# Resolving the expert gates inside the attention windows instead of after the first hidden layer

**Trace summary.** One profiled execution on the slowest core, in us unless ns is written; L12 is line 12 of the kernel. 1 busy time (PEld: TensorE's weight loads), 2 busy tenths in 40 slices (PEclk: granted clock), 3 DMA queues, 4 the chain that ended last, 5 costly groups with the idle time before them and its releaser, 6 DMA issues.

```text
span 4548.7 us, 48678 instructions; the slowest of 8 cores (4530.5 to 4548.7 us)
## 1 busy us (share of the span) xinstructions
PE 4108.7 (90%) x19776; PEld 1914.7 (42%) x19776; DVE 1143.0 (25%) x1978; ACT 902.9 (20%) x1417; POOL 76.6 (2%) x92
## 2 busy tenths in 40 slices
PE   5865555749999999999999999999999999999995
PEld 3333333414444444444444444444444444444442
DVE  1016666251111111111111111111111111111116
ACT  1224444301111111111111111111111111111111
POOL 0000000000000000000000000000000000000000
PEclk9885555769999999999999999999999999999997
DMA  6652000012222222222222222222222222222211
GB/s 113 101 83 52 19 19 19 1 19 38 38 38 37 38 38 37 38 38 37 40 43 44 42 37 38 38 38 38 37 38 38 37 38 37 38 38 40 43 30 74
DMA packets 97484, 187.27 MB, mean 41 GB/s; under 512 B 3426, under 2 KB 24290, under 8 KB 97258
## 3 DMA queue, kind: packets, MB, share of 16 engines
q0 software_dynamic: 89616, 157.36, 20.5%
q1 hardware_dynamic: 7650, 26.81, 1.7%
HBM read 333.12 MB, written 8.39 MB: 75 GB/s over the span
## 4 chain that ended last, share of the span: by engine, by line
PE 86%; DVE 6%; issue 3%; DMA 2%; ACT 1%; DVEq 1%; ACTq 0%; POOLq 0%; SPq 0%
PE ps_y L151 39%; PE ps_h L151 39%; PE ps_qk L151 4%; PE ps_sc L151 2%; PE ps_pt L151 2%; DMA W1g<-wqkv 2%; DVE stats L401 1%; ACT probs_u L409 1%; DVEq L157 1%; DVE attn_sb L479 1%; DMA W2g<-wqkv 0%; DVE xpre L494 0%; DVE y_acc L797 0%; DVE outb L865 0%; DVE probsT L437 0%
## 5 line engine op out<-in xcount | busy, mean ns | idle before, releaser
L151 PE MATMUL ps_y<-W2g,hpr 128*128 128x512 bf16 x8192 | 1783.5, 380 | 0.4 <-DVE y_acc L797 0.4
L151 PE MATMUL ps_h<-x1T,W1g 128*128 128x512 bf16 x8192 | 1775.6, 379 | 0.0
L924 DVE SCALAR_TENSOR_TENSOR y_acc<-ps_y,wgt,y_acc 128x1024 f32<-128x1024 f32 x512 | 657.3, 1284 | 2810.7 <-PE ps_y L151 2810.1
L151 PEld LDWEIGHTS ps_y<-W2g,hpr 128*128 128x128 bf16 x8192 | 803.3, 98 | 971.9 <-issue 12.5
L151 PEld LDWEIGHTS ps_h<-x1T,W1g 128*128 128x128 bf16 x8192 | 802.1, 98 | 968.0 <-issue 3.0
L898 ACT ACTIVATE hpr<-ps_h,b1T 128x1024 bf16<-128x1024 f32 x512 | 569.9, 1113 | 2848.6 <-PE ps_h L151 2848.5
L151 PE MATMUL ps_sc<-k_b,q_b 64*128 64x384 bf16 x256 | 122.9, 481 | 197.3 <-ACT probs_u L409 195.2
L409 ACT ACTIVATE probs_u<-ps_sc,stats 128x384 bf16<-128x384 f32 x256 | 149.4, 584 | 229.5 <-DVE stats L469 221.3
L151 PE MATMUL ps_qk<-xT_S,W1g 128*128 128x512 bf16 (+3 forms) x640 | 140.0, 389 | 48.1 <-DMA W1g<-wqkv 41.6
L401 DVE TENSOR_REDUCE stats<-ps_sc 128x1 f32<-128x384 f32 x256 | 138.9, 546 | 3.9 <-issue 1.0
L151 PE MATMUL ps_pt<-I_b,probs_u 128*128 128x128 bf16 x768 | 128.5, 305 | 1.2 <-ACT probs_u L409 1.2
(11 more groups left out here) (90 smaller groups left out, 675.4 us busy)
## 6 DMA issues: line engine op xcount, KB each, us to landing
W1g<-w POOLq DMA_DIRECT2D x32, 2048.0 KB, 14.9
W2g<-w POOLq DMA_DIRECT2D x32, 2048.0 KB, 14.6
W1g<-wqkv POOLq DMA_DIRECT2D x20, 1024.0 KB, 11.2
xch_q<-xh SPq DMA_DIRECT2D x18, 512.0 KB
xch<-xh SPq DMA_DIRECT2D x16, 512.0 KB
out<-outb SPq DMA_DIRECT2D x16, 512.0 KB, 2.6
W2g<-wqkv POOLq DMA_DIRECT2D x1, 2048.0 KB, 21.7
mask_s<-maskl SPq DMA_DIRECT2D x1, 192.0 KB
```

The costliest lines, as they stand in the source:

```text
L151: lambda t: t.matmul(_d, _l, _r, start=_s, stop=_e))(dst, lhsT, rhs, start, stop)
L924: ev = DV((lambda _tq, _pp, _e: lambda v: v.scalar_tensor_tensor(out=y_acc[:, _tq, :], in0=ps_y[_pp][:], scalar=wgt[:, _tq, _e:_e + 1], in ...
```

**Old kernel.**

| what | value |
|---|---|
| timed runs | 4546.9 and 5138.31 us |
| profiled execution | 4550.35 us |
| its span (slowest core) | 4548.7 us |
| spans of the eight cores | 4530.5 to 4548.7 us |
| PE (TensorE matmul) busy | 4108.7 us, 90% of the span |
| DVE (VectorE) busy | 1143.0 us, 25% |
| ACT (ScalarE) busy | 902.9 us, 20% |
| chain that ended last | PE 86%, DVE 6%, issue 3%, DMA 2% |

**Task.**

```python
x = _layernorm(x + windowed_attention(x, w_qkv))       # 16 heads of 64, windows of 128, 3 windows of keys
gate_probs = softmax(x @ Wg + bg)                      # 8 experts
topk_probs, topk_idx = top_k(gate_probs, 2)
weights = onehot(topk_idx) * topk_probs / sum(topk_probs)
h = gelu(einsum('bsd,edf->bsef', x, W1) + b1)          # all 8 experts, d_ff 4096
y = einsum('bsef,efd->bsed', h, W2) + b2
x = _layernorm(x + einsum('bsed,bse->bsd', y, weights))
```

**Patch.** The gating matmuls of a chunk, its exponential and its resolve become five more pieces (p5 to p9) behind the four that transpose x1, so that a chunk is finished inside the window loop, one piece per step. They use the same bank as the transposes (ps_tm), and the first piece of the next chunk waits for the end of the resolve. Chunks 14 and 15, which have no window steps behind them, run their nine pieces one after the other at the end. The transpose of the gate weights and the start of y_acc with b2 are issued ahead of unit 0. The separate gating block, with two sets of scratch columns, is gone, and the waits on single chunks' weights go with it.

```diff
@@ gen_tail_mm_pieces
+                    if state["wtail"] is not None:
+                        w_.append((s_dv, state["wtail"]))
+                    if state["ug"] is not None:
+                        w_.append((s_ac, state["ug"]))
...
+        def p5():
+            MM(ps_tm[:, 0:8], ones_f[:], bg_s[:], start=True, stop=False,
+               waits=[(s_dv, tm["cast2"]), (s_x, v_bg), (s_dv, v_ones)])
+            gmm = None
+            for dc in range(8):
+                gmm = MM(ps_tm[:, 0:8], x1T[:, dc, 128 * j:128 * (j + 1)], wg_b[:, dc, :],
+                         start=False, stop=(dc == 7),
+                         waits=[(s_w, g_wg)], inc=(s_mm if dc == 7 else None))
+            tm["gmm"] = gmm
+
+        def p6():
...
+            nmg = DV(lambda v: v.reduce_max(out=stc(C_NMG), in_=ps_tm[:, 0:8],
+                                            axis=AX.X, negate=True),
+                     waits=ngw, inc=s_dv, drain=False)
+            state["ug"] = AC(lambda s: s.activation(out=U8, in_=ps_tm[:, 0:8],
+                                                    func=AF.Exp, bias=stc(C_NMG)),
...
+        def p7():
+            DV(lambda v: v.reduce_max(out=stc(C_M2G), in_=U8, axis=AX.X), waits=[(s_ac, state["ug"])])
+            DV(lambda v: v.tensor_scalar(out=G8A, in0=U8, scalar1=stc(C_M2G), scalar2=None, op0=ALU.is_ge))
+            DV(lambda v: v.scalar_tensor_tensor(out=G8B, in0=G8A, scalar=-1e30, in1=U8,
+                                                op0=ALU.mult, op1=ALU.add))
+
+        def p8():
+            DV(lambda v: v.reduce_max(out=stc(C_M2G), in_=G8B, axis=AX.X))
+            DV(lambda v: v.tensor_scalar(out=G8A, in0=U8, scalar1=stc(C_M2G), scalar2=None, op0=ALU.is_ge))
+
+        def p9():
+            DV(lambda v: v.scalar_tensor_tensor(out=G8B, in0=U8, scalar=1.0, in1=G8A,
+                                                op0=ALU.mult, op1=ALU.mult, accum_out=stc(C_SSG)))
+            DV(lambda v: v.reciprocal(out=stc(C_RIG), in_=stc(C_SSG)))
+            state["wtail"] = DV((lambda _j: lambda v: v.tensor_scalar(
+                out=wgt[:, _j, :], in0=G8B, scalar1=stc(C_RIG), scalar2=None, op0=ALU.mult))(j),
+                inc=s_dv)
...
+        return [p1, p2, p3, p4, p5, p6, p7, p8, p9]
@@ end of the windows
-    while pend_tmpiece:
-        pend_tmpiece.pop(0)()
+        plan_tail_mm(pend_tailmm.pop(0))
@@ ahead of unit 0: the gating matmuls of all chunks go, the start of y_acc comes
-    for tq in range(NCH):
...
-        MM(ps_y[0][:, 8 * tq:8 * tq + 8], ones_f[:], bg_s[:],
-           start=(tq == 0), stop=False, waits=w_)
...
+    for i in range(NCH):
+        g = i // 8
+        cw = alias_w + ([(s_mm, wtmm)] if wtmm is not None else [])
+        cp = DV((lambda _i: lambda v: v.tensor_copy(out=wb8[:], in_=wgt[:, _i, :]))(i),
+                waits=cw, inc=s_dv, drain=False)
...
+        ev = DV((lambda _i, _pp: lambda v: v.tensor_copy(out=y_acc[:, _i, :], in_=ps_y[_pp][:]))(i, pp),
+                waits=[(s_mm, gend)], inc=s_dv)
@@ unit loop, between the hidden layer and the output product
-        if u == 0:
-            emit_gating_resolve()
-            emit_wt_yinit()
```

More of the change, by code:

```diff
@@ L574, in p2 @@
         def p2():
-            cast = DV((lambda _j: lambda v: v.tensor_copy(
+            tm["cast1"] = DV((lambda _j: lambda v: v.tensor_copy(
                 out=x1T[:, 0:4, 128 * _j:128 * (_j + 1)], in_=ps_tm[:, 0:512]))(j),
                 waits=[(s_mm, tm["mm1"])], inc=s_dv, drain=False)
-            bk_tm.release = [(s_dv, cast)]
-            x1cast_v[(j, 0)] = cast
         def p3():
@@ L585, in p3 @@
                 if q4 == 0:
-                    w_ += bk_tm.rw()
+                    w_.append((s_dv, tm["cast1"]))
                 mm = MM(ps_tm[:, 128 * q4:128 * q4 + 128],
@@ L594, in p4 @@
         def p4():
-            cast = DV((lambda _j: lambda v: v.tensor_copy(
+            tm["cast2"] = DV((lambda _j: lambda v: v.tensor_copy(
                 out=x1T[:, 4:8, 128 * _j:128 * (_j + 1)], in_=ps_tm[:, 0:512]))(j),
                 waits=[(s_mm, tm["mm2"])], inc=s_dv, drain=False)
-            bk_tm.release = [(s_dv, cast)]
-            x1cast_v[(j, 1)] = cast
-        return [p1, p2, p3, p4]
+        def p5():
[7 more added lines that the diff above has]
+            tm["gmm"] = gmm
@@ new lines, in p6 @@
+        def p6():
+            ngw = [(s_mm, tm["gmm"])]
+            if state["ug"] is not None:
+                ngw.append((s_ac, state["ug"]))
+            nmg = DV(lambda v: v.reduce_max(out=stc(C_NMG), in_=ps_tm[:, 0:8],
[3 more added lines that the diff above has]
+                                                    func=AF.Exp, bias=stc(C_NMG)),
+                             waits=[(s_dv, nmg)] + ([(s_x, state["dbg_u"])] if state["dbg_u"] is not None else []),
+                             inc=s_ac)
+            bk_tm.release = [(s_dv, nmg), (s_ac, state["ug"])]
@@ new lines, in p9 @@
+        def p9():
[5 more added lines that the diff above has]
+                inc=s_dv)
+            if debug:
+                state["dbg_u"] = SY((lambda _j: lambda e: e.dma_start(
+                    out=d_u[128 * _j:128 * (_j + 1), :], in_=U8))(j),
+                    waits=[(s_dv, state["wtail"])], inc=s_x)
@@ L603, in build_nc, with plan_tail_mm @@
+        return [p1, p2, p3, p4, p5, p6, p7, p8, p9]
+    def plan_tail_mm(j, bt=None):
+        for pc in gen_tail_mm_pieces(j):
+            pc()
     avg_by_wh = {}
-    x1cast_v = {}
     x1ap_v = {}
@@ L684, in build_nc @@
         pend_work.pop(0)[1]()
-    while pend_tailmm:
-        pend_tmpiece += gen_tail_mm_pieces(pend_tailmm.pop(0))
+    while pend_tmpiece:
+        pend_tmpiece.pop(0)()
     pend_tailmm += [NCH - 2, NCH - 1]
     while pend_tailmm:
-        pend_tmpiece += gen_tail_mm_pieces(pend_tailmm.pop(0))
-    while pend_tmpiece:
-        pend_tmpiece.pop(0)()
+        plan_tail_mm(pend_tailmm.pop(0))
     win_mm_end = p.val[s_mm]
@@ L704, in build_nc @@
     wb8 = sb(stk_D, "wb8", [128, NEXP], BF16)
-    d_init = [(s_dv, win_dv_end), (s_ac, win_ac_end)]
+    win_dv_late = max(evac_v[(NCH - 1, 15)], x1ap_v[NCH - 1])
+    d_init = [(s_dv, win_dv_late), (s_ac, win_ac_end)]
     ps_h = [psum(stk_D, f"ps_h{i}", [128, 1024]) for i in range(2)]
@@ L709, in build_nc @@
     bk_y = [Bank(t[:], d_init) for t in ps_y]
-    alias_w = [(s_mm, win_mm_end), (s_dv, win_dv_end), (s_ac, win_ac_end), (s_x, p.val[s_x])]
+    alias_w = [(s_mm, win_mm_end), (s_dv, win_dv_late), (s_ac, win_ac_end), (s_x, p.val[s_x])]
     wld = {}
@@ new lines, in build_nc @@
+    wtmm = None
+    prev_cp = None
+    for i in range(NCH):
[3 more added lines that the diff above has]
+                waits=cw, inc=s_dv, drain=False)
+        w_ = [(s_dv, cp)] + bk_y[g].rw()
+        wtmm = MM(ps_y[g][0:NEXP, 128 * (i % 8):128 * (i % 8) + 128], wb8[:], I_b[:],
+                  start=(i % 4 == 0), stop=(i % 4 == 3), waits=w_, inc=s_mm)
+    wt_ev = None
@@ new lines, in build_nc @@
+    for g in range(2):
+        wt_ev = DV((lambda _g: lambda v: v.tensor_copy(out=wT_b[:, 1024 * _g:1024 * (_g + 1)],
+                                                       in_=ps_y[_g][0:NEXP, :]))(g),
+                   waits=[(s_mm, wtmm)], inc=s_dv, drain=False)
+    for i in range(NCH):
+        pp = i % 2
+        gend = None
+        for dh in range(2):
+            w_ = [(s_dv, wt_ev), (s_w, g_b2)] + (bk_y[pp].rw() if dh == 0 else [])
+            gend = MM(ps_y[pp][:, 512 * dh:512 * (dh + 1)], wT_b[:, 128 * i:128 * (i + 1)],
+                      b2_b[:, 512 * dh:512 * (dh + 1)],
+                      start=True, stop=True, waits=w_, inc=(s_mm if dh == 1 else None))
+        ev = DV((lambda _i, _pp: lambda v: v.tensor_copy(out=y_acc[:, _i, :], in_=ps_y[_pp][:]))(i, pp),
+                waits=[(s_mm, gend)], inc=s_dv)
+        bk_y[pp].release = [(s_dv, ev)]
@@ L926, in build_nc @@
                 in1=y_acc[:, _tq, :], op0=ALU.mult, op1=ALU.add))(tq, pp, e),
-                waits=[(s_mm, gend), (s_dv, wtail_v[tq])], inc=s_dv)
+                waits=[(s_mm, gend)], inc=s_dv)
             bk_y[pp].release = [(s_dv, ev)]
@@ L944, in build_nc @@
             SY((lambda _i: lambda e: e.dma_start(out=d_w[128 * _i:128 * (_i + 1), :], in_=wgt[:, _i, :]))(i),
-               waits=[(s_dv, y_done)], inc=s_x)
+               inc=s_x)
     for i in range(9, NCH):
```

**Effect.**

| | before | after |
|---|---|---|
| undisturbed timed runs | 4543.3 to 4549.0 us | 4506.6 to 4515.0 us |
| profiled execution | 4550.35 us | 4507.79 us |
| its span | 4548.7 us | 4506.2 us |
| spans of the eight cores | 4530.5 to 4548.7 us | 4496.2 to 4506.2 us |

A forecast was written before the change was run, and what follows sets the result against it. TensorE was taken to bound the feed-forward part except around unit 0, and a loop of short VectorE, ScalarE and TensorE steps the windows. Saving 56 us less 31 us gives 25 us, from 4546.9 to 4522 us, range 4498 to 4546.

The forecast's parts named there:

- A net saving of 25 us: Whole kernel: 56 us saved around unit 0 less 31 us paid in the windows, from 4546.9 to 4522 us.
- The terms around unit 0: Around unit 0: the TensorE wait, the gating matmuls and the output matmuls together save 56 us.
- The 47.9 us: Behind unit 0's hidden layer: TensorE's idle time, with gating exponentials queued behind Gelus, leaves the path entirely.
- the 13.2 us of gating matmuls: Behind the windows: about 8 us remain because chunks 14 and 15 still resolve serially; 5 us saved.
- The output matmuls of unit 0: Behind unit 0's hidden layer: following busy work instead of idle time, they take 55.3 instead of 57.3 us; 2 saved.
- the 1.2 us for the last eviction of the y_acc start: Ahead of unit 0's output matmuls: this eviction, moved ahead of the hidden layer, no longer holds TensorE for 1.2 us.
- The price in the windows: Attention windows: fourteen chunks resolve there, 2.2 us of each counted as exposed, 31 us in all.
- The rule behind it: Window loop: work put ahead of the score maximum lengthens the loop, work behind it hides; longest VectorE idle time 1.33 us.
- The other side: Windows hide nothing: 3.8 us per chunk plus 0.7 us of waiting, 63 us, 4554 us; over 2% slower given chance 0.03.

**Why the prediction was right, and which term was off.**

**The main cause.** The change saves time because TensorE no longer waits 47.9 us behind unit 0's hidden layer for the gate weights. Fourteen of the sixteen chunks are resolved while the attention windows run, and the windows pay only 20.2 us for it: 428.8 us from the first to the last xpre before, 449.1 after. Merely issuing the whole resolve ahead of unit 0, outside the windows, moved the wait to another place (45.8 us) and took 4538.8 to 4545.2 us, some 5 us less than before. So the order alone gives little; what counts is that the resolve runs while TensorE has other work.

**The direction and the size of the saving.** A net saving of 25 us was forecast, 4522 us; the ratio is 0.9924, about 34 us, and the runs took 4506.6 to 4515.0 us, inside the stated range of 4498 to 4546. The mechanism was as forecast: a wait around unit 0 goes, a smaller price in the windows comes.

**The terms around unit 0.** They were put at 56 us and measured 54.5. The 47.9 us went. Of the 13.2 us of gating matmuls 5 were to be saved; from the last xpre to the end of the gating work ahead of the next block it was 22.9 us before (854.99 - 832.06, where the gating matmuls end) and 18.3 after (862.48 - 844.18, where the last weights are resolved), 4.6 saved. The output matmuls of unit 0 were to fall from 57.3 to 55.3 us and did, to 55.25. Only the 1.2 us for the last eviction of the y_acc start was wrong: in the trace before, the first output matmul starts at 995.55 us, together with that eviction (995.56) and not behind it, and TensorE waits 0.37 us there.

**The price in the windows: the term that was mis-sized.** Each of the 14 chunks resolved inside the windows was priced at 3.0 us of resolve and 0.8 us of matmuls, of which 2.2 us were counted as exposed, 31 us in all. It measured 20.2 us, 1.44 for each chunk. This one term makes up most of the distance between 25 and 34 us; the 1.5 us too many around unit 0 go the other way. (The 3.0 us were themselves a little high: 47.9 us over sixteen chunks holds the table load and the end of the Gelus as well, and in the trace before the sixteen resolves run from 915.08 to 959.83 us, 2.8 us each.) The rule behind it was right: what stands ahead of the score maximum lengthens the loop, what stands behind it hides. But it was not applied step by step, and the loop has two steps and two maxima, of which the first releases the transposes. Nine pieces to a chunk put the long pieces p7 and p9 of even chunks (the first and the last third of the resolve on VectorE) into the place in front of VectorE's 1.33 us wait, of which 0.43 and 0.45 us are left there, and those of odd chunks into the loop. That is a matter of counting steps. With one empty step put into each odd chunk the windows took 442.4 us, with one in every chunk, which puts all long pieces into the loop, 458.2 us and the kernel 0.9948 of before. The instructions were the same in both: the price of the resolve in the windows is 13.6 us in one order and 29.4 in another. The forecast 31 us is close to the second, the order in which no long piece hides. What the remaining 13.6 us consist of was not taken apart.

**The other side.** The strongest way to a loss, that the windows hide nothing and the resolve costs 63 us there, 4554 us in all, did not come. Even with all long pieces in the loop the windows cost 29.4 us more than before.

**What the profile could have said beforehand.** VectorE was busy 64.94 us of 100 in the windows, and that figure sets no price: it became 68.57 with the resolve inside. The Trainium skill, "Perfetto Trace Analysis", section "Identifying Performance Opportunities", says to look at the gaps of the most-contended engine and at what each waits for. The traces agree with that: in the gap of 1.33 us ahead of the eviction, which the transposes end, a long piece fits, and 0.43 to 0.45 us are left behind it. The busy share by itself does not tell apart the two kernels that do the same VectorE work in other steps and whose windows differ by 15.8 us (458.2 - 442.4).

**Where the gain could have been had without the price.** In the kernel before, the gating exponentials stood behind sixteen Gelus in ScalarE's program order, so VectorE sat idle while TensorE did the hidden layer, and worked while TensorE waited. With only the sixteen maxima and exponentials put ahead of the Gelus, and the rest of the resolve beside the hidden layer, the time was 0.9895 of before (0.9872 to 0.9917), 4494.9 to 4502.1 us against 4506.6 to 4515.0 for the kernel after. The windows took 429.0 us, as before, and TensorE did not wait at all behind the hidden layer.

**What to carry to other kernels.**

When a block of small serial work leaves one engine waiting, first look at which in-order queue it stands in: a few instructions moved ahead of that queue can free it at no price elsewhere. If the work is to be spread into a loop, price each piece by the place it takes in the loop's chain of waits, not by the busy share of its engine: in front of a wait it is free up to the wait's length, elsewhere it costs up to its own (moving the long pieces of the odd chunks into the wait gave 6.6 us where their lengths promised 10). Count the steps: with an odd number of pieces and a loop of period two, each second chunk falls into the wrong places.

**What the runs showed that was not expected.**

- Sixteen exponentials of 128x8 took 2.63 us one behind the other, 0.16 us each, where each took 0.27 us and a turn between ScalarE and VectorE when its maximum came just before it; a chunk's resolve without that turn took 2.2 us of VectorE (852.67 to 854.89 us) against 2.8 with it (915.08 to 917.88, from exponential to exponential, in the kernel before).
- The change of function on ScalarE took 1.28 us in every trace (the table load ahead of the Gelus). The Trainium skill, "ScalarE: Activation LUTs", section "Table sets: the hidden batching unit", gives about 2.7 us for one load; here it is half of that. In the kernel before, where it lay on the path, the last Gelu ended at 913.76 us and the first exponential started at 915.08, 1.32 us for the whole change.
- Matmuls right behind a stretch at the lower clock were slower: 57.33 us for unit 0's 256 output matmuls in the kernel before instead of 55.25, with a granted clock of 0.97 over that stretch and 0.50 in the 35 us ahead of it, of which TensorE was busy for 20.2 (1.0 and 0.5 being the 2.4 and 1.2 GHz levels). The kernel before has two such blocks, unit 0's hidden layer (57.58 us) and its output product (57.33), and so has the one with the exponentials ahead of the Gelus (57.36 and 57.30). The kernel after has one, the hidden layer (57.63), and then 55.25. That is 1.8 of the 6.4 us by which its way around unit 0 is shorter than that of the kernel with the exponentials ahead; some 4 more are the block of gating matmuls behind the windows, most of which the kernel after runs inside them.
